# Attention and expert layer: another order of VectorE's copies and of TensorE's next transposes

**Trace summary.** The page is one execution under the profiler, slowest core; times in us unless marked ns, Lnnn a source line. Parts: engine busy times, 40 slices in busy tenths (PEclk is TensorE's granted clock), DMA queues, the critical chain, the costliest instruction groups (busy, mean ns, idle before and its releaser), DMA issues. The chain is left out here.

```text
span 1549.4 us, 30305 instructions
## 1 busy us (share of the span) xinstructions
PE 1443.8 (93%) x8091; PEld 1181.8 (76%) x8091; DVE 989.9 (64%) x2543; ACT 641.0 (41%) x1797; POOL 733.9 (47%) x860
## 2 busy tenths in 40 slices
PE   2889779999899999999899999899999999899998
PEld 2878447888688888888787888688888888787777
DVE  8634651786677777777442677577777877445443
ACT  1011123666455555555111666455555555312211
POOL 6041231666666666665400566666667666100300
PEclk9999899999999999999999999999999999999999
DMA  5700314101576776675213110367767767311101
GB/s 176 277 35 1 128 62 150 42 27 27 169 204 204 208 211 201 204 219 158 95 50 121 56 47 24 90 202 216 207 199 209 219 203 209 108 47 60 60 27 41
DMA packets 190840, 201.01 MB, mean 130 GB/s; under 512 B 26531, under 2 KB 150467, under 8 KB 189636
## 3 DMA queue, kind: packets, MB, share of 16 engines
q1 hardware_dynamic: 145188, 110.17, 23.3%
q0 software_dynamic: 27456, 81.95, 17.6%
q10 hardware_dynamic: 18144, 8.27, 1.8%
HBM read 189.72 MB, written 10.57 MB: 129 GB/s over the span
## 5 line engine op out<-in xcount | busy, mean ns | idle before, releaser
L1569 POOL DMA_INDIRECT vb<-in_vrows,vidx x256 | 247.7, 968 | 124.1 <-issue 69.9
L1734 DVE CUSTOM_DVE_ANT_0 smin<-sps,mask 128x576 f32<-128x576 f32 x256 | 193.7, 757 | 140.0 <-PE sps L1593 113.1
L1621 PE MATMUL ops<-pT,vb 128*128 128x128 f32 x2048 | 271.2, 276 | 0.3 <-DMA vb<-in_vrows,vidx 0.3
L1454 POOL TENSOR_TENSOR qc<-qc,qs 128x256 f32<-128x256 f32 x160 | 158.7, 1010 | 226.7 <-DVE qs L1434 226.6
L1667 ACT COPY pT<-tps 128x512 f32<-128x512 f32 x256 | 150.2, 587 | 276.5 <-PE tps L1603 273.8
L1621 PEld LDWEIGHTS ops<-pT,vb 128*128 128x128 f32 x2048 | 249.5, 192 | 0.6 <-DMA vb<-in_vrows,vidx 0.5
L1564 POOL DMA_INDIRECT kq<-in_kpages,kidx x186 | 181.5, 976 | 87.9 <-POOL vidx L1557 50.1
L1690 ACT ACTIVATE pm<-smin,low 128x544 f32<-128x544 f32 x256 | 191.8, 749 | 45.4 <-DVE low L1734 42.2
L1591 PE MATMUL sps<-kq 128*128 128x288 f32 x512 | 167.9, 410 | 6.3 <-issue 2.5
L1603 PE MATMUL tps<-cst,pm 128*128 128x128 f32 x1024 | 157.6, 277 | 16.3 <-DVE pm L1754 15.9
L1603 PEld LDWEIGHTS tps<-cst,pm 128*128 128x128 f32 x1024 | 122.8, 141 | 60.8 <-DVE pm L1754 41.6
(11 more groups left out here) (349 smaller groups left out, 2538.9 us busy)
## 6 DMA issues: line engine op xcount, KB each, us to landing
kq<-in_kpages SPq DMA_DIRECT2D x770, 64.0 KB
kq<-in_wqkv SPq DMA_DIRECT2D x48, 256.0 KB, 2.7
toep<-scratch_kpad SPq DMA_DIRECT2D x16, 512.0 KB, 5.1
worw<-in_wo SPq DMA_DIRECT2D x28, 256.0 KB, 2.7
rtab<-scratch_ropetab SPq DMA_DIRECT2D x2, 2048.0 KB, 10.4
scratch_vnew<-qc SPq DMA_DIRECT2D x64, 64.0 KB, 1.8
vb<-in_vrows,vidx POOLq DMA_INDIRECT x256
vn<-scratch_vnew ACTq DMA_DIRECT2D x64, 64.0 KB
```

The costliest lines, as they stand in the source:

```text
L1454: half = pool.tensor_tensor(cos_part[:, :, o], cos_part[:, :, o], sin_part[:, :, 1 - o], ALU.add)
L1569: pool.indirect_dma_start(vb[:, s, c, :], None, vrows, bass.IndirectOffsetOnAxis(vidx[:, s, c:c + 1], 0)).then_inc(v_in[s], 16)
L1621: last = pe.matmul(ops[:, s, h * P:(h + 1) * P], vb[:, s, c, h * HD:(h + 1) * HD], pT[:, us, c * P:(c + 1) * P], start=(h == 0 and c == 0) ...
L1734: dve.tensor_tensor_reduce(out=sm[:, us, :].rearrange("p (j n) -> p j n", j=2), in0=sps[:, us, :, 0:CA], in1=mask[:].rearrange("p (j n) -> ...
```

**Starting point.**

| what | value |
|---|---|
| median of three runs | 1551.74 us (1550.67 to 1553.91) |
| profiled execution: its own time, and its span | 1551.55 us, 1549.4 us |
| busy share of the span: TensorE, VectorE, ScalarE, GpSimd | 93%, 64%, 41%, 47% |
| 500 to 520 us (attention): TensorE, VectorE busy; DMA | 19.44 us, 16.18 us; 215 GB/s |
| one output copy, one mask, one query copy, one spread on VectorE | 0.68, 0.55, 0.65, 0.68 us |
| waits of VectorE's minimum for TensorE, 430 to 770 us | 48.9 us in 45 waits, longest 1.6 us |
| waits of TensorE (products and weight loads) for the scaling, same stretch | 27.3 us in 56 waits |
| waits of SyncE for scores before page loads, same stretch | 39.7 us in 27 waits |
| waits of GpSimd for value products, same stretch | 26.5 us in 25 waits |

**Computes.**

```python
scores = jnp.einsum('bqhd,bkhd->bhqk', q, k_all) * SCALE
scores = jnp.where(valid[:, None, None, :], scores, -1e+30)
probs = jax.nn.softmax(scores, axis=-1)
o = jnp.einsum('bhqk,bkhd->bqhd', probs, v_all)
...
scores = xf @ Wr.T
top_vals, top_idx = jax.lax.top_k(scores, TOPK)
gates = jax.nn.softmax(top_vals, axis=-1)
G = jnp.zeros((N, K), xf.dtype).at[jnp.arange(N)[:, None], top_idx].set(gates)
h = jnp.einsum('nd,krd->nkr', xf, A)
out = jnp.einsum('nkr,kdr->nd', h * G[:, :, None], B)
```

**Change tried.** The query copy for the next batch moves from the third to the fourth unit, ahead of its minimum. The output copy of a batch moves from the end of the fourth unit of the next batch to the end of the first unit of the batch behind that. In the expert layer the transposes of the next pair go into the first rank tile, each right behind the final products of a tile, and the next scores behind both; the copies of ScalarE and the subtraction of VectorE that belong to them move along, and the last pair is a body of its own.

```diff
--- before.py
+++ after.py
@@ -1719,7 +1719,7 @@
                 for m in range(NU):
                     s, h, us = m // HH, m % HH, m % 2
                     u, b = i * NU + m, i * 2 + s
-                    if h == 2 and not (last and s == 1):
+                    if h == 3 and not (last and s == 1):
                         fetch(b + 1, 1 - s)
                     if h == 0:
 
@@ -1739,8 +1739,8 @@
                     j = i if m >= HH else i - 1
                     if m % HH == 1 and not (first and m < HH):
                         keep_fresh(j * 2 + 1 - m // HH)
-                    if m % HH == 3 and not (first and m < HH):
-                        out(j * 2 + 1 - m // HH, 1 - m // HH)
+                    if h == 0 and not first:
+                        out(b - 2, s)
 
             def scale(m, u, u_batch):
 
@@ -1769,6 +1769,7 @@
                 body(i, False, False)
             body(NB // 2 - 1, False, True)
             scale(NU - 1, NB * HH - 1, NB - 1)
+            out(NB - 2, 0)
             keep_fresh(NB - 1)
             out(NB - 1, 1)
     k.end_phase(ctx, True)
@@ -1988,20 +1989,40 @@
 
         @block.tensor
         def _(pe):
-            def body(it, first):
-                for s in S2:
-                    at = it * 2 + s + 1
-                    pe.wait_ge(yt_ready, at)
-                    if not first:
-                        pe.wait_ge(fin_ready, at - 2)
-                    for c in range(KC):
-                        last = pe.transpose(pa[:, s, c * P:(c + 1) * P], yt[:, s, c * P:(c + 1) * P], k.c("ident"))
-                    last.then_inc(y3T_done, 1)
-                for s in S2:
-                    pe.wait_ge(y3T_kept, it * 2 + s + 1)
-                    for c in range(KC):
-                        last = pe.matmul(psc[:, s, 0:E3], y3T[:, s, c, :], wr[:, c, :], start=(c == 0), stop=(c == KC - 1))
-                    last.then_inc(sc_done, 1)
+            def turn_y3(it, s, bank):
+
+                pe.wait_ge(yt_ready, it * 2 + s + 1)
+                for c in range(KC):
+                    last = pe.transpose(bank[:, c * P:(c + 1) * P], yt[:, s, c * P:(c + 1) * P], k.c("ident"))
+                last.then_inc(y3T_done, 1)
+
+            def score(it, s):
+
+                pe.wait_ge(y3T_kept, it * 2 + s + 1)
+                for c in range(KC):
+                    last = pe.matmul(psc[:, s, 0:E3], y3T[:, s, c, :], wr[:, c, :], start=(c == 0), stop=(c == KC - 1))
+                last.then_inc(sc_done, 1)
+
+            def final(it, s, first):
+
+                if not first:
+                    pe.wait_ge(fin_ready, it * 2 + s - 1)
+                for c in range(EC):
+                    if first and s == 0:
+                        pe.wait_ge(b_low, c + 1)
+                    if c % KC == 0:
+                        pe.wait_ge(half_kept[s], it * 2 + 1 + c // KC)
+                    for n, (g, b) in enumerate(((hgh, bh), (hgh, bl), (hgl, bh))):
+                        last = pe.matmul(pa[:, s, :], g[:, s, c, :], b[:, c, :], start=(c == 0 and n == 0),
+                                         stop=(c == EC - 1 and n == 2))
+                last.then_inc(fin_done, 1)
+
+            for s in S2:
+                turn_y3(0, s, pa[:, s, :])
+            for s in S2:
+                score(0, s)
+
+            def body(it, first, last_pair):
                 for s in S2:
                     pe.wait_ge(yl_kept, it * 2 + s + 1)
                     for j in range(2):
@@ -2019,27 +2040,28 @@
                                                 k.c("ident"))
                         last.then_inc(half_done[s], 1)
                 for s in S2:
-                    for c in range(EC):
-                        if first and s == 0:
-                            pe.wait_ge(b_low, c + 1)
-                        if c % KC == 0:
-                            pe.wait_ge(half_kept[s], it * 2 + 1 + c // KC)
-                        for n, (g, b) in enumerate(((hgh, bh), (hgh, bl), (hgl, bh))):
-                            last = pe.matmul(pa[:, s, :], g[:, s, c, :], b[:, c, :], start=(c == 0 and n == 0),
-                                             stop=(c == EC - 1 and n == 2))
-                    last.then_inc(fin_done, 1)
-            peeled(pe, TILES // 2, body)
+                    final(it, s, first)
+                    if not last_pair:
+                        turn_y3(it + 1, s, pr[:, s, 0, :])
+                if not last_pair:
+                    for s in S2:
+                        score(it + 1, s)
+            ends_peeled(pe, TILES // 2, body)
 
         @block.scalar
         def _(act):
             for s in S2:
                 act.copy(yt[:, s, :], k.y3[:, s, :]).then_inc(yt_ready, 1)
 
-            def body(it, first):
-                for s in S2:
-                    act.wait_ge(y3T_done, it * 2 + s + 1)
-                    act.copy(y3T[:, s].rearrange("p c t -> p (c t)"), pa[:, s, :]).then_inc(y3T_kept, 1)
-                    act.copy(yh[:, s].rearrange("p c t -> p (c t)"), pa[:, s, :]).then_inc(yh_kept, 1)
+            def keep(it, s, bank):
+
+                act.wait_ge(y3T_done, it * 2 + s + 1)
+                act.copy(y3T[:, s].rearrange("p c t -> p (c t)"), bank).then_inc(y3T_kept, 1)
+                act.copy(yh[:, s].rearrange("p c t -> p (c t)"), bank).then_inc(yh_kept, 1)
+            for s in S2:
+                keep(0, s, pa[:, s, :])
+
+            def body(it, first, last):
                 for s in S2:
                     act.wait_ge(nm3_ready, it * 2 + s + 1)
                     act.activation(ex[:, s, :], sc[:, s, :], ACT.Exp, bias=nm[:, s, :]).then_inc(ex3_done, 1)
@@ -2053,22 +2075,25 @@
                         act.wait_ge(half_done[s], it * 2 + half + 1)
                         act.copy(hgh[:, s, half * KC:(half + 1) * KC].rearrange("p c t -> p (c t)"), pr[:, s, half, :])\
                             .then_inc(half_high[s], 1)
-            peeled(act, TILES // 2, body)
+                if not last:
+                    for s in S2:
+                        keep(it + 1, s, pr[:, s, 0, :])
+            ends_peeled(act, TILES // 2, body)
 
         @block.vector
         def _(dve):
             TS, TT = dve.tensor_scalar, dve.tensor_tensor
             PER = 20
 
-            def parts(it):
-
-                for s in S2:
-                    dve.wait_ge(yh_kept, it * 2 + s + 1)
-                    TT(yl[:, s], y3T[:, s], yh[:, s].bitcast(F32), ALU.subtract).then_inc(yl_kept, 1)
-
-            def body(it, first):
+            def part(it, s):
+
+                dve.wait_ge(yh_kept, it * 2 + s + 1)
+                TT(yl[:, s], y3T[:, s], yh[:, s].bitcast(F32), ALU.subtract).then_inc(yl_kept, 1)
+            for s in S2:
+                part(0, s)
+
+            def body(it, first, last_pair):
                 link = Link(dve, e_steps, it * PER)
-                parts(it)
                 for s in S2:
                     at = it * 2 + s + 1
                     dve.wait_ge(sc_done, at)
@@ -2104,8 +2129,10 @@
                     if not first:
                         dve.wait_ge(out_done[s], it * 16)
                     TT(fin[:, s, :], pa[:, s, :], xres[:, s, :], ALU.add).then_inc(fin_ready, 1)
+                    if not last_pair:
+                        part(it + 1, s)
                 assert link.n == PER, link.n
-            peeled(dve, TILES // 2, body)
+            ends_peeled(dve, TILES // 2, body)
     k.end_phase(ctx)
```

**Outcome.** New time over old: 0.9841, so faster.

The changed kernel takes 1526.38 us (median of four, 1525.17 to 1526.85); the kernel before takes 1551.2 us in the same comparison. The ratio is 0.9841 (95% interval 0.9824 to 0.9857). The span of the profiled execution goes from 1549.4 to 1523.8 us, 25.6 us less.

The account below looks back on a forecast made before the run. TensorE was taken to set the pace in attention, held up by a late VectorE tile. From 1551.7 us, 28 (31 less 3 for late transfers) and 1.8 for the expert layer give 1522 us, range 1515 to 1537.

Parts of the forecast that it names:

- The mechanism: Attention loops: output copy and mask back to back delay one VectorE minimum, so TensorE's transposes wait; minimum some 0.6 us earlier.
- main term: Attention loops: 0.39 and 0.60 us of stalls go, 0.5 us a batch over 64 batches, 31 us.
- TensorE as the floor: Attention: stall-free unit takes 2.25 plus 0.11 us on TensorE; VectorE needs about 8.7 us, batch under 10 us.
- Late transfers: Attention batches: 3 us taken off the expected gain for places where a transfer lands late.
- the strongest way to a slower kernel: Attention: query copy comes on TensorE's path, say 0.15 us net over 64 batches, 1561 us; slower had chance 0.03.
- the likeliest miss: Attention: gathered pages land too late for the shorter batch, half of the gain is lost, 1537 us.
- The expert layer: Expert layer: final products fill the 0.6 us gap between first and second transposes, three times, 1.8 us.

**Why the prediction was right, and which terms were mis-sized.**

It expected 1522 us, and 1526.4 us was measured: 24.8 us less than before, where 29.8 were expected. The mechanism holds, and its main term was too large. A unit is one key head of one batch, and a batch has four. VectorE's fused minimum comes between a unit's scores and their exponentials, the scaling behind it makes the tile that TensorE transposes in the next unit, and the pitch is the time from the scores of one unit to those of the next. A stall is what the pitch behind a batch's second unit has over 2.36 us; steady batches are those away from the start of a half and from late transfers.

**The cause.** The prediction said that VectorE's output copy and mask, back to back ahead of the first minimum of a batch, made a scaled tile late for which TensorE then stood still, in every batch. That is the main cause of the measured 24.8 us (1551.2 to 1526.4 us, ratio 0.9841, 0.9824 to 0.9857). Moving the output copy alone gave 1527.9 us of 1551.1. Leaving out the masks with the output copy in its old place gave 1525.1. Moving the query copy alone gave 1550.9 (ratio 0.9998, 0.9988 to 1.0009). And an unread copy of 0.49 us added to the changed kernel cost time where the output copy had stood (1533.1 us), and less in a place where VectorE waits for TensorE (1528.5 us in the same comparison). In the steady batches of these kernels the stall of TensorE is the time by which the first minimum starts later than 1.55 us behind its scores: 1.94 and 2.15 us in two neighbouring batches before, with stalls of 0.39 and 0.60 us, and 1.26 to 1.56 us after, with none. "In every batch" is nearly so: three batches of the kernel before, besides the first of each half, had none; they come behind a start-up or a late transfer.

**TensorE as the floor.** It said that without a stall the scores behind a batch's second unit come 2.36 us after its own (2.25 plus 0.11 for one extra transpose), and that VectorE has room for a batch of under 10 us. Measured: 2.35 to 2.36 us, and 9.96 to 9.97 us a batch in most of them, in every kernel in which output copy and mask do not stand together. The extra copy of 0.49 us a batch in the place where VectorE waits for TensorE left the steady batches at 9.96 to 10.1 us.

**The size of the attention term.** It took 0.5 us a batch, the mean of two neighbouring batches of the first half (0.39 and 0.60), times 64, 31 us; less 3 us for transfers that land late, 28. The two halves together gave 25.2 us (12.1 and 13.1). The mis-sized term is the 31 us: over all batches the stalls behind the start-ups add up to 26.4 us before and 0.5 us after, so 25.9 us went. In the second half the steady stall was 0.43 us a batch, not 0.50 (batches of 10.36 and 10.44 us by turns, against 9.97 after). The second and the eighteenth batch of the first half, the eighteenth of the second and the first of each had no stall, and the last two of each half about 0.32 us. Two neighbouring batches were taken for all 64. The rest of the 25.2 us is small: late transfers took back 1.7 us, and the two start-ups were 0.9 us shorter together, which comes and goes between executions.

**Late transfers.** It named gathered pages that land too late for the shorter batch as the likeliest miss, with half the gain lost, and took off 3 us for late transfers in its sum. They do land later for the shorter batch, at a price of 1.7 us and not of half the gain. Behind the seventeenth batch of each half TensorE stops for key pages, and the pitch there is 1.25 and 0.87 us over 2.25 us, where before it was 0.42 and 0.39 us over: 1.3 us more. The other 0.4 us are mostly waits of a few hundredths of a microsecond at batch starts of the second half (2.25 becomes 2.29 to 2.35 us in about a third of the batches).

**The query copy.** It gave as the strongest way to a slower kernel that the query copy ahead of the fourth minimum comes on TensorE's path. With that move alone the time did not change. It also said that the copy has room there, and it does: the minimum behind it still waits 1.2 us for TensorE. That move was not needed for the gain.

**The expert layer.** It expected 1.8 us from next transposes that no longer wait between two pairs of tiles, three stops of 0.6 us. The two traces differ by 2.0 us there, with these stops gone. The medians with and without this part (1526.4 and 1527.2 us) do not contradict it, and are too coarse to show it.

**What to carry to other kernels.**

When the busiest engine waits a little in every round, find the instruction of the helper engine whose result comes late, list what stands ahead of it in that round, and compare the time at which the result is ready with the time at which it is needed. Here an engine at 64% busy held up one at 93% because two pieces of its once-a-round work lay together at one place; one piece moved was enough here, and the second move brought nothing. Add up the stall over all rounds instead of multiplying that of two neighbours.

**What the runs showed of the hardware.**

- **VectorE's copies differ by where they read.** The output copy, 512 columns from PSUM, took 0.68 us and held the next instruction up by 0.60 us. A copy of 640 columns within SBUF took 0.49 us and held it up by 0.40 to 0.42 us. The Trainium skill (VectorE: DVE Perf Modes, "Why PSUM operands drop a tier") says that a PSUM operand keeps an fp32 operation out of the mode that fetches two elements at a time through both SBUF ports; the trace agrees, with fewer columns taking longer.
- **The same instruction took longer in some places.** In the timelines of 440 to 740 us the query copy's median was 0.66 us before and 0.48 us after, the mask's 0.56 and 0.48 us. With only the output copy moved, the query copy in its old place took 0.48 us too; with only the query copy moved, the mask still took 0.56. So 0.08 us of the earlier minimum are the mask's own. Why the durations differ, no run here shows.
- **GpSimd waits for some instructions of VectorE and not for others.** GpSimd's copy of three indices takes 0.19 us by itself. Where it started within a scaling of VectorE, it ended just after it (here 0.04 us, in the changed kernel with an unread copy added ahead of the mask):

```profile
489.84 0.48 DVE L1756 TENSOR_SCALAR pm<-pm,rv 128x512 f32<-128x512 f32 x1
...
489.89 0.47 POOL L1557 COPY kidx<-kpage 128x3 int32 x1
```

  Over the attention halves of all eight kernels 176 such copies started within a scaling, and each ended 0.02 to 0.05 us after it. Another 161 started within the output copy or the minimum, both of which read PSUM, and took their usual time. The Trainium skill (SBUF — State Buffer, "SBUF: two separate sides") describes a port pair that one of the two engines takes for a whole instruction while the other waits; the copies within a scaling fit that.
- **One start-up cost more by the clock.** In the profiled execution of the kernel after, TensorE waited 2.16 us for key pages behind the first batch, and then ran at a lower clock: eight value products took 1.92 us instead of 1.06. The busy time by stretches shows it (start:end and length in us; busy us of TensorE products, weight loads, VectorE, ScalarE and GpSimd, with counts; then granted clock, DMA share and GB/s; 1.00 is 2.4 GHz, and the means of 0.63 and 0.57 hold a part at 1.2 GHz):

```profile
404.00:408.60 4.60, 2.40 (x16) 1.68 (x14) 2.81 (x9) 2.58 (x6) 3.38 (x5) 1.00 0.70 207
408.60:411.50 2.90, 2.78 (x11) 2.40 (x12) 0.99 (x4) 0.31 (x1) 2.29 (x3) 0.63 0.79 221
411.50:413.00 1.50, 1.50 (x9) 1.45 (x8) 0.48 (x2) 1.02 (x3) 0.68 (x4) 0.57 0.74 224
413.00:415.00 2.00, 2.00 (x17) 1.85 (x16) 0.94 (x4) 0.71 (x2) 1.70 (x2) 1.00 0.94 289
```

  One unit took 3.93 us there instead of 2.35. The kernel before waited 2.26 us at the same place and kept its clock; in its second half it was the one with such a unit (3.43 us), behind an idle time of 1.97 us, with a granted clock of 0.59 from 1003 to 1005 us. So the longer idle time was the one without a fall, and this comes and goes between executions.
- **A gather that starts late, always in the same two batches.** GpSimd's second gather of value rows in the seventeenth and in the last batch of each half starts after 1.6 to 2.1 us of idle time with nothing to wait for in the records, in all eight kernels (1.8 us once and 1.6 to 1.7 us in some, about 2.1 us in the kernel before); the next ones start after 0.30 us. Of the kernel after:

```profile
561.07 0.95 POOL L1569 DMA_INDIRECT vb<-in_vrows,vidx  x1 [2.02 <-issue]
...
571.38 0.75 PE L1591 MATMUL sps<-kq 128*128 128x288 f32 x2 [1.08 <-DMA kq<-in_kpages,kidx]
```

  The key pages that follow it land late, and TensorE waits 1.08 us. Behind the last batch there are none to fetch, and nothing waits. Why these batches, no run here shows.
